# Second layer of a four-layer graph kernel: chunks of the triangle that stay within the accumulator's banks, and all subtractions of logarithms on VectorE

### What is the reference?

```python
def _mobius_add(x, y):
    x2, y2, xy = sum(x*x), sum(y*y), sum(x*y)        # over the 64 features
    num = (1 + 2*xy + y2) * x + (1 - x2) * y
    den = 1 + 2*xy + x2 * y2
    return num / maximum(den, EPS)

def _logmap(y, x):
    u = _mobius_add(-x, y)
    un = clip(norm(u), EPS, 1 - 1e-5)
    return 2 / _lambda_x(x) * arctanh(un) * (u / un)

logs = vmap(lambda xi: _logmap(x, xi))(x)            # 2048 x 2048 pairs
v = sum(where(mask[..., None], logs, 0), axis=1)
return _expmap(v, x)
```

### What does the change do?

`CHUNKS` is laid out anew. A chunk is, where it can be, the four blocks of one row that lie in one bank of the accumulator. The shorter pieces beside the diagonal are put together in pairs of four blocks, within the upper and within the lower half of the rows. The number of chunks (34), of batches (17) and the blocks of each half stay. Pieces of one row in one chunk go from 46 to 40, and those of them that hold more than the diagonal block from 42 to 36. The pieces of the upper sums, which before were also cut where a bank ended, go from 64 to 40. `on_vector` is gone: VectorE takes the difference of the logarithms in all 17 batches, and GpSimd in none. The product of the last batch, on VectorE as before, has a semaphore of its own.

```diff
-TRI = [(j, i) for j in range(T) for i in range(j, T)]
-CHUNKS = [TRI[c:c + TC] for c in range(0, len(TRI), TC)]
+def blocks_of(j, g):
+
+    return [(j, i) for i in range(max(j, TC * g), TC * g + TC)]
+
+
+def chunks_of(rows):
+
+    full, rest = [], []
+    for j in rows:
+        for g in range(j // TC, NC):
+            piece = blocks_of(j, g)
+            if len(piece) == TC:
+                full.append(piece)
+            else:
+                rest.append(piece)
+    packed = []
+    while rest:
+        piece = rest.pop(0)
+        other = next(q for q in rest if len(q) + len(piece) == TC)
+        rest.remove(other)
+        packed.append(piece + other)
+    return full, packed
+
+
+UPPER_FULL, UPPER_REST = chunks_of(range(T // 2))
+LOWER_FULL, LOWER_REST = chunks_of(range(T // 2, T))
+CHUNKS = UPPER_FULL + UPPER_REST + LOWER_FULL + LOWER_REST
...
-def on_vector(b):
-
-    return b % 2 == 1 or b == NB - 1
...
-        if out and out[-1][2] == j and out[-1][0] + out[-1][1] == s:
+        if out and out[-1][2] == j and out[-1][0] + out[-1][1] == s and out[-1][3] + out[-1][1] == i:
...
-                b = p - LOG_LAG
-                if 0 <= b < NB and not on_vector(b):
-                    pool.wait_ge(S["ln_ready"], b + 1)
-                    nc.gpsimd.tensor_tensor(two("atn", b), two("atn", b), two("dist", b), ALU.subtract)\
-                        .then_inc(S["atn_ready"], 1)
...
-            def log_plus(b, k):
-
-                act.wait_ge(S["un_ready"], b + 1)
+            def log_plus(b, k, late=False):
+
+                if late:
+                    act.wait_ge(S["un_late"], 1)
+                else:
+                    act.wait_ge(S["un_ready"], b + 1)
...
-                if on_vector(b):
-                    v.wait_ge(S["ln_ready"], b + 1)
-                    step(dve.tensor_tensor(two("atn", b), two("atn", b), two("dist", b), ALU.subtract))
-                else:
-                    v.wait_ge(S["atn_ready"], sum(not on_vector(k) for k in range(b + 1)))
+                v.wait_ge(S["ln_ready"], b + 1)
+                step(dve.tensor_tensor(two("atn", b), two("atn", b), two("dist", b), ALU.subtract))
...
-                        .then_inc(S["un_ready"], 1)
+                        .then_inc(S["un_late"], 1)
```

More of the change, by code:

```diff
@@ L174, in build @@
         exp_ready masked_v masked_g prod0_ready prod0_read ut_ready t0_ready pad_set brow_ready brow_set held_ready
-        t1_ready xt_ready xa_ready gram_ready p_ready invs_ready un_ready ln_ready atn_ready
+        t1_ready xt_ready xa_ready gram_ready p_ready invs_ready un_ready un_late ln_ready
         w_ready wt_ready wlo_ready wup_ready sum1_done step lift_ready lift2_ready wa_ready wh_ready wh_read wh_set
@@ L464, in _ @@
                 act.wait_ge(S["w_ready"], p - 3)
-                log_plus(p - LOG_LAG, (p - LOG_LAG) % 4)
+                log_plus(p - LOG_LAG, (p - LOG_LAG) % 4, late=p == NB + LOG_LAG - 1)
                 log_minus(p - LOG_LAG, (p - LOG_LAG) % 4)
```

### What does the profiler show before the change?

How to read it: one execution, slowest core, us unless ns; L and a number is a source line. 1 busy time by engine, 2 the same in 40 slices (tenths; PEclk the granted TensorE clock), 3 DMA queues, 4 the chain that set the end, 5 groups by cost and what they waited for, 6 DMA issues and landing times.

```text
span 529.1 us, 6160 instructions
## 1 busy us (share of the span) xinstructions
PE 452.4 (86%) x2332; PEld 213.1 (40%) x2332; DVE 371.5 (70%) x580; ACT 276.9 (52%) x328; POOL 159.3 (30%) x108
## 2 busy tenths in 40 slices
PE   6887999999999998807898888885758699999997
PEld 1322222333333334504556656562336313122597
DVE  7779867221101046678999999997999998678575
ACT  3496866432223113486678767705885384645310
POOL 2616655400000002167788889820000000000000
PEclk9978999999999999956999999988898699999999
DMA  8993000000000000000000000000000000000001
GB/s 323 424 420 156 1 1 0 1 0 1 0 1 0 1 0 1 1 1 1 1 0 1 0 2 0 1 1 1 0 1 0 0 0 1 2 1 1 1 1 40
DMA packets 4171, 18.37 MB, mean 35 GB/s; under 512 B 1200, under 2 KB 1840, under 8 KB 2096
## 3 DMA queue, kind: packets, MB, share of 16 engines
q1 hardware_dynamic: 3696, 17.93, 8.3%
q10 hardware_dynamic: 448, 0.07, 0.1%
HBM read 17.47 MB, written 0.52 MB: 34 GB/s over the span
## 4 chain that ended last, share of the span: by engine, by line
PE 53%; DVE 33%; ACT 5%; issue 4%; POOL 4%; DMA 1%; ACTq 0%; DVEq 0%; POOLq 0%
PE ps L697 21%; DVE big L1423 7%; PE ps L808 5%; PE ps L935 4%; PE ps L667 3%; PE ps L996 3%; DVE ps L1453 3%; PE ps L797 3%; DVE big L1259 3%; PE ps L939 2%; PE ps L926 2%; DVE big L1286 2%; DVE big L1267 2%; DVE rowmax L1148 2%; PE ps L657 2%
## 5 line engine op out<-in xcount | busy, mean ns | idle before, releaser
L697 PE MATMUL ps<-big,ht 128*64 128x512 f32 x384 | 84.3, 594 | 0.0
L797 PE MATMUL ps<-big 128*128 128x512 f32 (+3 forms) x92 | 38.8, 538 | 25.1 <-DVE big L1273 25.0
L808 PE MATMUL ps<-big,feat 128*66 128x128 f32 (+3 forms) x368 | 59.8, 320 | 0.0
L1167 DVE TENSOR_TENSOR ht<-ps,st 128x512 f32<-128x512 f32 x6 | 4.2, 692 | 69.6 <-PE ps L710 69.6
L269 POOL TENSOR_TENSOR big<-big 128x1024 f32<-128x1024 f32 x16 | 43.0, 2688 | 30.6 <-ACT big L421 30.5
L808 PEld LDWEIGHTS ps<-big,feat 128*66 128x66 f32 x368 | 44.5, 141 | 18.7 <-issue 15.1
L513 ACT ACTIVATE big<-ps,st 128x1024 f32<-128x1024 f32 x32 | 35.6, 1114 | 30.0 <-PE ps L926 30.0
L697 PEld LDWEIGHTS ps<-big,ht 128*64 128x64 f32 x384 | 26.9, 137 | 51.3 <-issue 51.3
L1453 DVE SCALAR_TENSOR_TENSOR ps<-big,st 128x1024 f32<-128x1024 f32 x32 | 41.3, 1293 | 7.8 <-ACT big L513 7.0
L1148 DVE TENSOR_REDUCE rowmax<-ps 128x1 f32<-128x1024 f32 x32 | 37.9, 1220 | 10.2 <-PE ps L657 10.1
L359 ACT ACTIVATE big<-ps 128x512 f32 (+1 forms) x64 | 35.5, 595 | 16.6 <-PE ps L667 11.0
(11 more groups left out here) (248 smaller groups left out, 806.6 us busy)
## 6 DMA issues: line engine op xcount, KB each, us to landing
big<-in_adj_t SPq DMA_DIRECT2D x16, 1024.0 KB, 21.6
xs<-in_x SPq DMA_DIRECT2D x2, 256.0 KB, 3.4
out<-xs SPq DMA_DIRECT2D x4, 128.0 KB, 1.8
idf<-in_ident ACTq DMA_DIRECT2D x1, 64.0 KB, 3.4
w_sb<-in_w SPq DMA_DIRECT2D x1, 32.0 KB, 18.9
bias_sb<-in_bias SPq DMA_DIRECT2D x1, 32.0 KB, 18.5
sel_sb<-in_sel ACTq DMA_DIRECT2D x1, 2.0 KB, 3.7
wkq<-in_w_k ACTq DMA_DIRECT2D x1, 2.0 KB, 6.7
```

Source lines behind the costliest of these rows:

```text
L697: last = nc.tensor.matmul(ps[h * D:(h + 1) * D, 6 + n % 2, :], src, attn[:, j, c * CH:(c + 1) * CH], start=(j == 0), stop=(j == T - 1))
L797: last = nc.tensor.matmul(gram_bank(c)[:, s * P:(s + k) * P], xa[:, j * P:(j + 1) * P], xt[:, i * P:(i + k) * P], start=True, stop=True)
L808: return nc.tensor.matmul(ps[0:AUG, bank, (i % TC) * P:(i % TC + k) * P], src, w, start=first, stop=True, skip_group_check=True)
```

### How fast was the old version?

| what | value |
|---|---|
| time, median of 3 runs | 529.48 us (529.02 to 529.91) |
| profiled execution, its own time | 530.87 us |
| its span | 529.1 us |
| TensorE (PE) busy | 452.4 us, 86% |
| VectorE (DVE) busy | 371.5 us, 70% |
| ScalarE (ACT) busy | 276.9 us, 52% |
| GpSimd (POOL) busy | 159.3 us, 30% |

### Faster or slower?

New time over old: 0.9967, so close to no change.

Over 22 runs each, the changed kernel took 528.47 us (median, 525.41 to 530.10) and the kernel before 529.86 us (528.65 to 531.67) on the same chips. The ratio is 0.9967, with a 95% interval of 0.9953 to 0.9980: faster, by about 1.75 us.

What follows compares the result with a forecast made beforehand. VectorE was taken to bound the loop; added subtractions 9.8, less stretch 5, GpSimd wait 1.5, pieces 1.5 and TensorE wait 1, gave +0.8 us. Forecast 530.4 us, between 526.5 and 534.5 us.

Steps and rivals of the forecast that it cites:

- the sum: Whole kernel: 9.8 - 5 - 1.5 - 1.5 - 1 = +0.8 us against the time before.
- slower as the likeliest case: Whole kernel: slower by over 0.2% had chance 0.45, faster by over 0.2% 0.32, within 0.2% 0.23.
- VectorE bounds the loop: Loop, 300 to 310 us: VectorE busy 9.97 of 10 us, so its gains or losses reach the end nearly in full.
- The added subtractions: VectorE in the loop: eight more subtractions of 128x1024 at about 1.23 us undisturbed, +9.8 us (+11.7 at the mean).
- The stretch given back: VectorE's multiplies and subtractions lengthened by GpSimd's work on the same memory: most of 6.3 plus 2.0 us goes, -5 us.
- The waits: VectorE's idle time: the wait for GpSimd's subtraction goes, -1.5 us; that for TensorE before the hold shrinks by perhaps 1 us.
- The pieces: VectorE's first step on a chunk and lower masking: six fewer pieces in each, about -1.5 us together.

### Why was the prediction wrong?

- **The outcome.** I forecast 530.4 us, 0.9 us above the time before (the sum said 0.8), with slower as the likeliest case. It came out at 528.47 against 529.86 us, ratio 0.9967 (0.9953 to 0.9980). The time lay in the range, on the other side.
- **The main cause of the gain.** The second layer's loop lost 1.87 us on VectorE (128.80 to 126.93 us), and nearly all of it comes from the new chunks' shorter lists of pieces, which pay only once GpSimd no longer subtracts. Neither half of the change is faster alone: with the new chunks alone the ratio was 0.9997 (0.9979 to 1.0016), with the subtraction moved alone 1.0004 (0.9986 to 1.0021). The move of the subtraction from GpSimd to VectorE about pays for itself (the loop 0.19 us shorter), because VectorE then stands behind GpSimd only in the last steps of the loop. On that ground the new chunks take 1.68 us off the loop (128.61 to 126.93 us), 0.74 us of it in VectorE's first operation on a chunk (`hold`) and 0.50 us in its masking of the transposed weights (`lower`). With those eight subtractions left out on both engines, the same chunks took 2.16 us off the loop and 2.4 us off the time.
- **Why the new chunks gave nothing alone.** With GpSimd still subtracting, they took 1.3 us off `hold` and `lower` and lost 1.4 us again in the subtractions, multiplies and last product. In two batches of the middle of the loop GpSimd's mask multiply starts 0.3 to 0.4 us ahead of VectorE's multiply of the weights, with either chunks. There the old chunks cut the mask multiply into two pieces, and VectorE got in after the first; the new ones leave it whole, and VectorE's multiply went from 1.98 to 2.77 us and from 1.29 to 2.81 us.
- **That VectorE bounds the loop: right, with a gap.** From 300 to 310 us it is busy 9.97 us of ten before and after. But a full stretch does not mean that work added or taken counts in full. With the eight subtractions left out on both engines the loop was 124.45 us; with them on VectorE 128.61 us, both with the old chunks. Ten us of work cost 4.16 us, because without it VectorE waited 9.42 us for ScalarE and TensorE, and with it 4.65 us.
- **The added subtractions, +9.8 us: right as work.** They are 1.25 us each from start to start, 10.0 us in all.
- **The stretch given back, put at 5 us: too small, and the step that turned the sum.** The stretch is the time by which VectorE's operations last longer than alone because GpSimd is at work. Multiply, subtraction and last product (the product of distance and inverse root that VectorE takes in the last batch) together grew by 3.07 us where 10.0 were added, so 6.93 us of stretch went. I took off 5 of the 8.3 us I had counted in the multiply and the subtraction, and left out the one last product, which fell from 1.89 to 1.22 us. The reading behind it was right. With a GpSimd operation of no use put in where the subtraction had been, the stretch came back and the kernel took 546.95 us, ratio 1.0319 (1.0297 to 1.0342).
- **What the collision is.** An operation of VectorE that reads both its operands from SBUF and starts while GpSimd works on SBUF stands until GpSimd's is done: before, the multiply began at 307.59 us, 0.26 us behind GpSimd's, and ended 1.08 us after it. Started the other way round, GpSimd's operation takes 2.88 us in place of 2.36 and VectorE's keeps its 1.22. The distance products of VectorE, which read one operand from PSUM, stay at 0.68 us in every kernel, the one with the added GpSimd work too. The Trainium skill, "SBUF — State Buffer", section "Who interferes with whom", says that a VectorE instruction with two SBUF inputs contends with a GpSimd instruction that reads SBUF, and: "Issue order, not op shape, decides who blocks." The same page of the Trainium skill, section "Summary: rules for kernel authors", says that the second one to issue is blocked in full until the first has finished. The traces agree, with these numbers.
- **The waits, put at 1.5 us for GpSimd and 1 us for TensorE: the size about right, the reason for TensorE's part wrong.** The loop's idle time fell from 7.42 to 4.44 us, 2.98 in all. The wait for GpSimd's subtraction (1.5 us) went to nothing, that of `hold` for TensorE from 3.1 to 2.1 us. I put the second down to fewer pieces for TensorE. But with the new chunks alone it was 3.4 us, and with the subtraction moved alone 2.3 us, so most of it comes from the move, which by itself took 2.77 us off the idle time.
- **The pieces, put at 1.5 us: right in size.** `hold` fell by 0.81 us and `lower` by 0.83 us, of which the move alone already brought 0.07 and 0.33 us.
- **The sum.** 9.8 - 5 - 1.5 - 1.5 - 1 gave +0.8 us; measured it is +10.0 - 6.9 - 3.0 - 1.6 - 0.3 (the other operations) = -1.9 us, rounded from the rows of the loop. Of the 2.7 us between the two, 1.9 are the stretch. Two terms, of ten us and of seven, that nearly cancel were known to a few us only, and the chance of faster, 0.32, was too low for that.

### What carries over to other kernels?

Where VectorE and GpSimd both work on SBUF, compare the longest with the shortest instance of one operation of VectorE: the difference here (2.84 against 1.22 us) is waiting that the profile books as busy, and moving GpSimd's work to VectorE can cost less than half of its duration there (4.16 of 10.0 us here). See to it that GpSimd starts behind VectorE and has time to spare, so that it is the one that waits. Where it has to come first, its work in several pieces held VectorE up for less than the same work in one (1.29 us in place of 2.81). And try the parts of a change both alone and together: here each alone showed nothing, since the shorter lists were eaten up by longer waits behind GpSimd, and the move only paid for itself.

### What did the runs show that I had not expected?

- One added operation of GpSimd of 2.4 us in each of eight batches, with nobody waiting for it, cost 17.0 us (546.95 against 529.93 us of the kernel before), and 20.0 us in the loop against the changed kernel: as much as the eight operations last together (19.6 us), though they were on another engine. Single operations of VectorE took up to 3.27 us where 1.22 is their own.
- Shorter work on VectorE can leave the loop where it was: `hold` and `lower` were 1.3 us shorter with the new chunks alone, and the loop 0.1 us longer, as the same chunks made single operations of GpSimd longer that VectorE has to wait for.
- Eight subtractions left out, on either engine, took 4.35 us off a loop in which VectorE alone had spent 6.6 us on the stretch; the idle time rose from 7.42 to 9.42 us.
